# Gated delta attention between two feed-forward layers: seven small multiplications of each slot on VectorE in place of GpSimd

## The chip, the cores and the metric

The program runs on the 8 cores of one Trainium2 chip. Each core has five engines with their own instruction streams: TensorE (PE, matmul), VectorE (DVE), ScalarE (ACT), GpSimd (POOL) and SyncE (SP, which issues DMAs). They synchronise by semaphores. The metric is the device time of the slowest core, in microseconds (us).

## What is computed

The reference is a "macaron" block: half a feed-forward layer, a gated delta-rule attention with 16 heads of width 128, and half a feed-forward layer again. Of the attention, the part around the change is the recurrence over tokens with a decay for each key channel:

```
def step(S, inp):
    q_t, k_t, v_t, g_t, b_t = inp
    S = S * jnp.exp(g_t)[..., None]
    kv = jnp.einsum('bhk,bhkv->bhv', k_t, S)
    delta = (v_t - kv) * b_t[..., None]
    S = S + k_t[..., None] * delta[..., None, :]
    o_t = jnp.einsum('bhk,bhkv->bhv', q_t * scale, S)
    return (S, o_t)
```

The kernel does not step through tokens. It works on chunks of 128 tokens, and within a chunk it needs, for each key channel, the product of the decays `exp(g_t)` over blocks of 2, 4, 8, up to 128 tokens. Those products are what the change is about.

## The kernel before

Each core owns 512 tokens (one tile) of one of two sequences, and computes the state from up to four tiles (its own and those ahead of it). The attention is one pipeline of **slots**. In slot j, six stages work on different tiles: `project` on tile j mod 4, `mix` on the tile of the slot before, then `scores`, `inverse`, `chunks` and `finish`, each one slot further behind. So a head takes four slots. I call them slot 0, 1, 2 and 3, by the tile that `project` works on. They differ: the core's own tile (number 3), which also needs queries, is in `project` and `chunks` in slot 3, in `mix` and `finish` in slot 0, in `scores` in slot 1 and in `inverse` in slot 2. Four heads (16 slots) make one body of a hardware loop; a first body, three turns of the loop and a short tail do all 16 heads, so 64 slots.

The order on each engine is written out by hand: each engine has one loop over the slots with a fixed list of steps, and an instruction waits by `need(...)` until a semaphore has the count that says its inputs are there. An engine works strictly in this order.

The steps that matter here:

- ScalarE's `decays(j)` (L1229) makes the decay of each single token in slot j: a 128x512 tile `decay`.
- GpSimd's `longer_decays(j)` (L748) is the last step of its slot. It multiplies neighbours, 512 columns to 256, these to 128, and so on to 4: seven dependent instructions. The first six results lie in `decay_up`, the last in `chunk_decay`. Each waits for the one before by the semaphore `risen`.
- VectorE ends its slot with `scale_up(j, 6)` (L1564), `decayed_keys` (L1520), in slot 3 also `take_o` (L1618), then `new_state(j, 3)` (L1607), and `features(j)` (L1435 to L1444), which waits for ScalarE's square roots (L1303, L1304) and which GpSimd's `hidden` (L688, L691) waits for.
- VectorE's next slot begins with `turn_n(0)` (L1577), in slot 0 with copies of a head's columns and `finish_var` (L1628 to L1631) that ScalarE's `finish_root` (L1310) waits for, then `scale_up(0)` (L1564 on `decay`, and in slot 1 also L1567 for the queries). `scale_up(0)` is the one reader that waits for `risen`. After it come `pick(0)` (L1537, L1545) and `turn_n(1)` (L1581).
- TensorE's slot begins with `products(0)` (L879), in slot 3 the projection of the queries (L808, L783 into `wide`), `level_x(1)` (L896), which needs `turn_n(0)`, `grow(1)` (L924), which needs ScalarE's copy `take_x(1)` (L1238), `read_state(0)` (L964), and `products(1)` (L879), which needs `scale_up(0)` and `pick(0)`.

Of the kernel before, what the change touches and what calls it, by code (L numbers as in the profile page):

```python
# [25 lines left out]
ALU = mybir.AluOpType  # L26
# [5 lines left out]
NL = 7  # L32
# [39 lines left out]
def need(eng, signal, value):  # L72


    if value > 0:
        eng.wait_ge(signal.sem, value)
# [280 lines left out]
def head_body(nc, sh, d, h, mode, M, PS, Sm):  # L357
# [4 lines left out]
    def tile(stage, j):  # L362
        return (j - LAG[stage]) % NT
# [5 lines left out]
    def own(stage, j):  # L369

        return tile(stage, j) == sh.own

    def runs(stage, j):
        if stage == "tail":

            return mode == "tail" and j >= slots - NU
        if j < 0 or (stage == "finish" and not own(stage, j)):
            return False
        if mode == "first":
            return j >= LAG[stage]  # L380
        if mode == "tail":
            return j < LAG[stage]
        return True

    def sig(name, stage, per, before=None):

        if stage == "tail":
            return Signal(Sm[name], lambda j: per if runs(stage, j) else 0)
        before = per if before is None else before
        return Signal(Sm[name], lambda j: (per if own(stage, j) else before) if runs(stage, j) else 0)  # L390
# [44 lines left out]
    decay = sig("decay", "mix", 1)  # L435
# [6 lines left out]
    scaled = sig("scaled", "scores", 2 * NL, NL)  # L442
    risen = sig("risen", "mix", NL)
# [13 lines left out]
    state = sig("state", "chunks", NU)  # L457
# [75 lines left out]
    def block_decay(i, l):  # L533

        return M["decay"][:, i % 2, :] if l == 0 else M["decay_up"][:, i % 2, doff[l] - TT:doff[l] - TT + dlen[l]]
# [82 lines left out]
    with nc.Block() as block:  # L618
# [28 lines left out]
        def _(pool):  # L647
# [84 lines left out]
                need(pool, from_s, from_s.upto(j - 1))  # L732
                pool.tensor_tensor(keys("mix", j)[:, 1, :], M["q"][:, i % 2, :], block_decay(i, 0), ALU.mult).then_inc(Sm["qp"], 1)

            def longer_decays(j):

                if not runs("mix", j):
                    return
                i = tile("mix", j)
                need(pool, decay, decay.at(j, 1))  # L740
                need(pool, scaled, scaled.upto(j - 1))
                need(pool, state, state.upto(j - 1))
                for l in range(NL):
                    if l:
                        need(pool, risen, risen.at(j, l))
                    halves = block_decay(i, l).rearrange("p (n two) -> p n two", two=2)
                    nxt = block_decay(i, l + 1) if l < NL - 1 else M["chunk_decay"][:, i, :]
                    pool.tensor_tensor(nxt, halves[:, :, 0], halves[:, :, 1], ALU.mult).then_inc(Sm["risen"], 1)  # L748

            for j in range(slots):  # L750
                carry_tokens(j)
                hidden(j)
                weigh_hidden(j)
                squares(j)
                soft_fix(j)
                decayed_q(j)
                fill_blocks(j)
                longer_decays(j)

        @block.tensor  # L760
        def _(pe):
# [616 lines left out]
        def _(dve):  # L1378
# [127 lines left out]
            def softplus(j):  # L1506
# [3 lines left out]
                need(dve, splus, splus.at(j, 1))  # L1510
                dve.tensor_tensor(M["x"][:, :], M["x"][:, :], M["ln"][:, :], ALU.add).then_inc(Sm["splused"], 1)

            def decayed_keys(j):
                if not runs("mix", j):
                    return
                i = tile("mix", j)
                need(dve, decay, decay.at(j, 1))
                need(dve, kc, kc.at(j, 1))
                k = keys("mix", j)[:, 0, :]
                dve.tensor_tensor(k, k, block_decay(i, 0), ALU.mult).then_inc(Sm["kp"], 1)  # L1520
# [155 lines left out]
            for j in range(slots):  # L1676
# [50 lines left out]
                decayed_keys(j)  # L1727
                take_o(j)
                new_state(j, 3)
                features(j)  # L1730

    clear(nc, Sm.values())
# [281 lines left out]
```

## Time and profile before

| | before |
|---|---|
| median of 3 runs | 2440.16 us (2430.9 to 2449.96) |
| the profiled execution's own time | 2421.17 us |
| its span, slowest core (core 5) | 2419.4 us |
| spans of the eight cores | 2402.6 to 2419.4 us |
| mean granted TensorE clock, core 5 | 0.905 |
| busy: PE, DVE, ACT, POOL | 84%, 71%, 60%, 42% |

The span is from the first to the last instruction of the program on a core. A busy share is an average; what counts at a place is which wait ends last there. In a timeline row the columns are start, duration (us), engine, line, operation, out<-in, shape and count, and in brackets the idle time of that engine before the row and what ended it. Durations of instructions that follow each other on VectorE overlap by some 0.07 us.

### The profile page before, as it was taken

The numbers are of one execution on the slowest core, as the hardware profiler recorded it, in microseconds if no ns is written. First come the engines' busy times: TensorE is split into PE (matmuls) and PEld (weight loads), VectorE is DVE, ScalarE is ACT, GpSimd is POOL, SyncE is SP. The second block draws the span as 40 slices with busy tenths as digits, with TensorE's granted clock in tenths as the row PEclk, the third lists the DMA queues.
The fourth block names the chain that finished last, engine by engine and source line by source line (L and its number), as shares of the span: only waits on it lengthen the run. The fifth ranks groups of instructions, "written<-read, shape, count | busy, mean of one in ns | idle before, by whom it ended". The sixth has DMA issues, their size and how long they took to land. (4 is left out here: it accounts for less than half of the span.)

```text
span 2419.4 us, 97699 instructions; the slowest of 8 cores (2402.6 to 2419.4 us)
## 1 busy us (share of the span) xinstructions
PE 2027.0 (84%) x39440; PEld 1292.2 (53%) x39440; DVE 1727.8 (71%) x4996; ACT 1463.1 (60%) x4872; POOL 1004.1 (42%) x1671
## 2 busy tenths in 40 slices
PE   5867898888888888888788888888788888888788
PEld 2434555555555555555555555555555555555543
DVE  5746777677777877776687877687687878777523
ACT  2356666576666666665666666666666666766311
POOL 1034443445345544444345544445344454444300
PEclk9978898899889899988889899999889899989689
DMA  4000000000000000000000000000000000000201
GB/s 136 1 14 17 3 16 4 3 17 3 17 2 18 3 17 3 16 4 3 18 3 17 3 17 3 16 4 3 18 3 17 3 17 3 16 4 3 73 2 39
DMA packets 16300, 34.80 MB, mean 14 GB/s; under 512 B 2528, under 2 KB 5472, under 8 KB 15456
## 3 DMA queue, kind: packets, MB, share of 16 engines
q1 hardware_dynamic: 15552, 27.10, 3.5%
q8 instruction: 320, 5.24, 0.9%
q14 instruction: 140, 1.15, 0.2%
q10 hardware_dynamic: 288, 1.31, 0.1%
HBM read 26.05 MB, written 2.36 MB: 12 GB/s over the span
## 5 line engine op out<-in xcount | busy, mean ns | idle before, releaser
L706 POOL TENSOR_TENSOR h_del<-h_u,h_del 128x512 f32<-128x512 f32 x64 | 81.3, 1270 | 602.9 <-DVE h_del L1504 602.9
L783 PE MATMUL h_ps_kv<-yT,wqkv 128*128 128x512 f32 x512 | 322.3, 764 | 4.5 <-ACT h_keys L1114 4.5
L796 PE MATMUL h_ps_kv<-yT,wqkv 128*128 128x512 f32 x520 | 308.2, 680 | 8.5 <-PEq L84 5.6
L879 PE MATMUL h_ps_prods<-h_keys 128*32 128x16 f32 (+1 forms) x11776 | 236.5, 197 | 73.9 <-DVE h_seen L1545 26.0
L1564 DVE TENSOR_TENSOR h_keys<-h_keys,h_decay_up 128x512 f32<-128x512 f32 x384 | 294.1, 766 | 0.9 <-PE h_ps_prods L879 0.9
L1285 ACT COPY h_w<-h_ps_chain 128x128 f32<-128x128 f32 x256 | 67.4, 263 | 341.8 <-PE h_ps_chain L976 340.2
L879 PEld LDWEIGHTS h_ps_prods<-h_keys 128*32 128x32 f32 x11776 | 187.4, 118 | 134.4 <-issue 60.0
L1398 DVE SCALAR_TENSOR_TENSOR h_keys<-h_raw,h_convw,h_keys 128x512 f32<-128x512 f32 x192 | 173.0, 901 | 17.8 <-ACT h_keys L1114 15.2
L697 POOL TENSOR_TENSOR h_hT<-h_hT,w 128x256 f32<-128x256 f32 x64 | 46.8, 732 | 330.8 <-ACT h_hT L1172 330.8
L783 PEld LDWEIGHTS h_ps_kv<-yT,wqkv 128*128 128x128 f32 x512 | 112.0, 241 | 109.7 <-issue 99.5
L1398 DVE SCALAR_TENSOR_TENSOR h_v<-h_raw,h_convw,h_v 128x512 f32<-128x512 f32 x192 | 141.7, 738 | 35.8 <-ACT h_v L1114 32.8
L688 POOL TENSOR_TENSOR h_hid<-h_feat,w 128x256 f32<-128x256 f32 x192 | 147.4, 768 | 44.1 <-DVE h_feat L1444 31.0
L976 PE MATMUL h_ps_chain<-h_rhs,h_N 128*128 128x128 f32 x512 | 120.3, 317 | 52.2 <-DVE h_rhs L1595 41.7
L985 PEld LDWEIGHTS h_ps_chain<-h_w,h_kT 128*128 128x128 f32 x512 | 92.7, 203 | 133.2 <-ACT h_w L1285 82.0
L985 PE MATMUL h_ps_chain<-h_w,h_kT 128*128 128x128 f32 x512 | 120.7, 320 | 45.5 <-ACT h_w L1285 45.1
L1607 DVE SCALAR_TENSOR_TENSOR h_S<-h_S,h_chunk_decay,h_ps_chain 128x128 f32<-128x128 f32 x240 | 82.6, 344 | 104.0 <-PE h_ps_chain L985 69.1
L896 PE MATMUL h_ps_inv<-h_T,h_near_pairs 32*32 32x16 f32 x8192 | 117.0, 182 | 33.3 <-ACT h_N L1269 12.8
L976 PEld LDWEIGHTS h_ps_chain<-h_rhs,h_N 128*128 128x128 f32 x512 | 83.6, 193 | 106.3 <-DVE h_rhs L1595 70.2
L1595 DVE SCALAR_TENSOR_TENSOR h_rhs<-h_vT,h_beta,h_ps_chain 128x128 f32<-128x128 f32 x240 | 81.7, 341 | 71.2 <-PE h_ps_chain L964 49.4
L896 PEld LDWEIGHTS h_ps_inv<-h_T,h_near_pairs 32*32 32x32 f32 x8192 | 92.3, 109 | 72.5 <-issue 26.6
L748 POOL TENSOR_TENSOR h_decay_up<-h_decay_up 128x128 f32<-128x128 f32 (+4 forms) x320 | 118.9, 372 | 25.1
L1537 DVE COPY_PREDICATED h_near_pairs<-near,h_ps_prods 128x64 f32<-128x64 uint32 x320 | 77.3, 242 | 62.4 <-PE h_ps_prods L879 61.9
(233 smaller groups left out, 5287.0 us busy)
## 6 DMA issues: line engine op xcount, KB each, us to landing
wqkv<-in_wq SPq DMA_DIRECT2D x17, 256.0 KB, 2.7
wqkv<-in_wk SPq DMA_DIRECT2D x17, 256.0 KB, 3.1
wqkv<-in_wv SPq DMA_DIRECT2D x17, 256.0 KB, 4.0
x<-in_x SPq DMA_DIRECT2D x4, 1024.0 KB, 11.9
yT<-in_wo SPq DMA_DIRECT2D x1, 4096.0 KB, 16.5
ffn_w<-in_ffn_w SPq DMA_DIRECT2D x1, 1024.0 KB, 5.8
bwT_kept<-bwT SPq DMA_DIRECT2D x1, 1024.0 KB, 6.0
h_wg2h<-in_wg SPq DMA_DIRECT2D x16, 64.0 KB, 1.9
```

The source lines that it names most:

```text
L688: pool.tensor_tensor(to, M["feat"][:, i % 2, :, c:c + 1].broadcast_to([P, NU, 2 * HID]), wide_of(c), ALU.mult)\
L748: pool.tensor_tensor(nxt, halves[:, :, 0], halves[:, :, 1], ALU.mult).then_inc(Sm["risen"], 1)
L783: mm = pe.matmul(out[:, :], M["wqkv"][:, n % 2, x, t * P:(t + 1) * P], M["yT"][:, t, i * TT:(i + 1) * TT], start=(t == 0), stop=(t == sh.k ...
L796: mm = pe.matmul(PS["kv"][:, :], M["wqkv"][:, n % 2, XK, t * P:(t + 1) * P], M["yT"][:, t, i * TT:(i + 1) * TT], start=(t == 0), stop=(t = ...
L879: mm = pe.matmul(out, M["k"][:, i % 4, u * P + rows.start:u * P + rows.stop], right[:, :, u * per + first:u * per + first + n, 1, :], star ...
L896: mm = pe.matmul(flat(out[q, u * 16:u * 16 + 16], l), near_block(i, l)[q, cols], pairs(T[q, cols], l)[:, :, 0, :], start=True, stop=True)
L976: pe.matmul(PS["chain"][:, P:2 * P], M["N"][:, i % 2, u * P:(u + 1) * P], M["rhs"][:, u % 2, :], start=True, stop=True).then_inc(Sm["wps"], 1)
L985: mm = pe.matmul(PS["chain"][:, 2 * P:3 * P], M["kT"][:, i % 2, u * P:(u + 1) * P], M["w"][:, u * P:(u + 1) * P], start=True, stop=True)
L1398: dve.scalar_tensor_tensor(taps(i, x), M["raw"][:, x, t:t + TT], M["convw"][:, x * TAPS + t:x * TAPS + t + 1], taps(i, x), ALU.mult, ALU.a ...
L1564: dve.tensor_tensor(kk, kk, both_decays(dl, l), ALU.mult).then_inc(Sm["scaled"], 1)
L1595: dve.scalar_tensor_tensor(M["rhs"][:, u % 2, :], v, beta, PS["chain"][:, 0:P], ALU.mult, ALU.add).then_inc(Sm["rhs"], 1)
L1607: dve.scalar_tensor_tensor(new, M["S"][:, u % 2, :], M["chunk_decay"][:, i, u:u + 1], PS["chain"][:, 2 * P:3 * P], ALU.mult, ALU.add).then ...
```

## The change

`longer_decays` moves from GpSimd's list to VectorE's, between `new_state(j, 3)` and `features(j)`. Its waits and its seven multiplications stay as they are.

```diff
@@ gpsimd
-            def longer_decays(j):
-
-                if not runs("mix", j):
-                    return
-                i = tile("mix", j)
-                need(pool, decay, decay.at(j, 1))
-                need(pool, scaled, scaled.upto(j - 1))
-                need(pool, state, state.upto(j - 1))
-                for l in range(NL):
-                    if l:
-                        need(pool, risen, risen.at(j, l))
-                    halves = block_decay(i, l).rearrange("p (n two) -> p n two", two=2)
-                    nxt = block_decay(i, l + 1) if l < NL - 1 else M["chunk_decay"][:, i, :]
-                    pool.tensor_tensor(nxt, halves[:, :, 0], halves[:, :, 1], ALU.mult).then_inc(Sm["risen"], 1)
-
...
                 fill_blocks(j)
-                longer_decays(j)
@@ vector
+            def longer_decays(j):
...
+                    dve.tensor_tensor(nxt, halves[:, :, 0], halves[:, :, 1], ALU.mult).then_inc(Sm["risen"], 1)
+
...
                 new_state(j, 3)
+                longer_decays(j)
                 features(j)
```

VectorE's instructions at the end of a slot 3 and the start of a slot 0 in the loop's body, before; what stands in brackets are the semaphores that the row waits for:

```order
L1520 TENSOR_TENSOR h_keys<-h_keys,h_decay 128x512 [waits h_kc,h_decay]
L1607 SCALAR_TENSOR_TENSOR h_S<-h_S,h_chunk_decay,h_ps_chain 128x128 [waits h_state,h_to_s]
L1435 TENSOR_TENSOR h_root<-h_root 128x4 [waits h_hid,h_roots]
L1444 TENSOR_SCALAR h_feat<-h_cos 128x4
L1577 STREAM_TRANSPOSE h_T<-h_near_pairs 128x128 [waits h_filled,h_x_ready,h_picked]
L1564 TENSOR_TENSOR h_keys<-h_keys,h_decay 128x2x256 [waits h_qp,h_kp,h_risen,h_decay,h_prods]
```

And the same place in the changed kernel, whose line numbers are lower by one here (L1607 is L1606) and by 16 in `features` (L1435 is L1419):

```order
L1519 TENSOR_TENSOR h_keys<-h_keys,h_decay 128x512 [waits h_kc,h_decay]
L1606 SCALAR_TENSOR_TENSOR h_S<-h_S,h_chunk_decay,h_ps_chain 128x128 [waits h_state,h_to_s]
L1510 TENSOR_TENSOR h_decay_up<-h_decay 128x256 [waits h_state,h_scaled,h_decay]
L1510 TENSOR_TENSOR h_decay_up<-h_decay_up 128x128 [waits h_risen]
L1510 TENSOR_TENSOR h_decay_up<-h_decay_up 128x64 [waits h_risen]
L1510 TENSOR_TENSOR h_decay_up<-h_decay_up 128x32 [waits h_risen]
L1510 TENSOR_TENSOR h_decay_up<-h_decay_up 128x16 [waits h_risen]
L1510 TENSOR_TENSOR h_decay_up<-h_decay_up 128x8 [waits h_risen]
L1510 TENSOR_TENSOR h_chunk_decay<-h_decay_up 128x4 [waits h_risen]
L1419 TENSOR_TENSOR h_root<-h_root 128x4 [waits h_hid,h_roots]
L1428 TENSOR_SCALAR h_feat<-h_cos 128x4
L1576 STREAM_TRANSPOSE h_T<-h_near_pairs 128x128 [waits h_filled,h_x_ready,h_picked]
```

The seven now stand ahead of `features`, of `turn_n(0)` and of all of VectorE's next slot; nothing else on VectorE moved. On GpSimd, the end of a slot in the changed kernel, where the seven rows stood between the last two of these three:

```order
L721 COPY h_T<-h_T 32x4x32 [waits h_filled]
L724 COPY h_N<-h_NC 32x4x32 [waits h_filled] x4
L660 COPY h_raw<-h_raw 128x3 [waits h_raw,h_conv,h_filled]
```

GpSimd goes straight on to the next slot's carried tokens (L658, L660) and `hidden`. The lists of TensorE, ScalarE and SyncE are the same as before.

## Rows read from the trace of the kernel before

**Rows 1.** Page, part 1: busy time, share of the span, instructions.

```profile
PE 2027.0 (84%) x39440; PEld 1292.2 (53%) x39440; DVE 1727.8 (71%) x4996; ACT 1463.1 (60%) x4872; POOL 1004.1 (42%) x1671
```

**Rows 2.** Waits of VectorE: us in total, times, longest us.

```profile
DVE h_root L1435 <- ACT h_root L1304: 27.2, 34, 2.8
...
DVE h_keys L1564 <- POOL h_chunk_decay L748: 23.7, 29, 2.4
```

**Rows 3.** VectorE groups by form: shape and count | busy us, mean ns.

```profile
L1537 DVE COPY_PREDICATED h_near_pairs<-near,h_ps_prods 128x64 f32<-128x64 uint32 x320 | 77.3, 242 | 62.4 <-PE h_ps_prods L879 61.9
...
L1412 DVE SCALAR_TENSOR_TENSOR h_sq_hv<-h_ps_wide,h_vT 128x128 f32<-128x128 f32 x256 | 58.5, 284 | 0.0
```

**Rows 4.** Timeline of VectorE, from a slot 1 into a slot 2.

```profile
1377.75 0.41 DVE L1567 TENSOR_TENSOR h_keys<-h_keys,h_decay_up 128x256 f32<-128x256 f32 x1
...
1379.69 0.16 DVE L1435 TENSOR_TENSOR h_root<-h_root 128x4 f32<-128x4 f32 x1 [0.65 <-ACT h_root L1304]
...
1380.45 0.16 DVE L1441 TENSOR_TENSOR h_cos<-sum,h_inv 128x4 f32<-128x4 f32 x1
1380.64 0.20 DVE L1442 COPY h_feat<-h_root 128x4 f32<-128x4 f32 x1
```

**Rows 5.** Timeline of TensorE, the same place.

```profile
1381.32 0.44 PE L896 MATMUL h_ps_inv<-h_T,h_near_pairs 32*32 32x16 f32 x32 [0.17 <-DVE h_T L1577]
```

**Rows 6.** Timeline, VectorE and GpSimd, end of a slot 3.

```profile
1310.78 0.86 DVE L1564 TENSOR_TENSOR h_keys<-h_keys,h_decay_up 128x512 f32<-128x512 f32 x1
1311.57 0.88 DVE L1520 TENSOR_TENSOR h_keys<-h_keys,h_decay 128x512 f32<-128x512 f32 x1
...
1310.49 0.61 POOL L748 TENSOR_TENSOR h_decay_up<-h_decay 128x256 f32<-128x256 f32 x1
```

**Rows 7.** Timeline, ScalarE and TensorE, start of the slot 0 behind it.

```profile
1317.38 0.21 ACT L1310 ACTIVATE h_fsd<-h_fvar 128x4 f32<-128x4 f32 x1 [1.70 <-DVE h_fvar L1631]
...
1318.84 0.45 PE L879 MATMUL h_ps_prods<-h_keys 128*32 128x16 f32 x32 [0.65 <-DVE h_near_pairs L1537]
```

**Rows 8.** Timeline, VectorE and TensorE, from a slot 0 into a slot 1.

```profile
1477.92 0.29 DVE L1441 TENSOR_TENSOR h_cos<-sum,h_inv 128x4 f32<-128x4 f32 x1
1478.33 0.38 DVE L1443 COPY h_feat<-sum 128x4 f32<-128x4 f32 x1
1479.04 0.44 PE L896 MATMUL h_ps_inv<-h_T,h_near_pairs 32*32 32x16 f32 x32 [0.36 <-DVE h_T L1577]
1480.35 0.69 DVE L1564 TENSOR_TENSOR h_keys<-h_keys,h_decay 128x512 f32<-128x512 f32 x1 [1.27 <-POOL h_chunk_decay L748]
1482.72 0.66 PE L879 MATMUL h_ps_prods<-h_keys 128*32 128x32 f32 x32 [1.78 <-DVE h_seen L1545]
```

**Rows 9.** Timeline of VectorE, from a slot 2 into a slot 3.

```profile
1408.58 0.40 DVE L1435 TENSOR_TENSOR h_root<-h_root 128x4 f32<-128x4 f32 x1 [0.69 <-ACT h_root L1304]
...
1415.87 0.75 DVE L1398 SCALAR_TENSOR_TENSOR h_q<-h_raw,h_convw,h_q 128x512 f32<-128x512 f32 x1 [4.52 <-ACT h_q L1114]
```

**Rows 10.** Timeline, VectorE beside GpSimd, at two places.

```profile
1306.34 1.26 POOL L709 TENSOR_TENSOR h_x<-h_x,h_del 128x512 f32<-128x512 f32 x1
1306.50 1.65 DVE L1564 TENSOR_TENSOR h_keys<-h_keys,h_decay_up 128x512 f32<-128x512 f32 x1
...
1343.23 2.10 POOL L724 COPY h_N<-h_NC 32x128 f32<-32x128 f32 x4
1343.45 0.68 DVE L1564 TENSOR_TENSOR h_keys<-h_keys,h_decay_up 128x512 f32<-128x512 f32 x1
```

**Rows 11.** Stretches: length, busy of PE, PEld, DVE, ACT, POOL (count), granted clock, DMA.

```profile
1313.67:1345.01 31.34, 24.99 (x588) 16.50 (x586) 25.61 (x77) 23.71 (x84) 12.73 (x19) 0.99 0.02 5
1443.55:1477.18 33.63, 27.57 (x588) 17.61 (x586) 25.71 (x78) 23.70 (x84) 12.73 (x19) 0.90 0.02 5
...
433.80:464.70 30.90, 27.59 (x584) 17.67 (x584) 22.32 (x66) 20.69 (x71) 14.94 (x24) 0.87 0.01 3
1379.70:1408.60 28.90, 25.40 (x584) 16.99 (x584) 22.16 (x67) 20.82 (x71) 14.92 (x24) 0.94 0.01 3
```

More of the change, by code:

```diff
@@ L1511, in softplus @@
                 dve.tensor_tensor(M["x"][:, :], M["x"][:, :], M["ln"][:, :], ALU.add).then_inc(Sm["splused"], 1)
+            def longer_decays(j):
+                if not runs("mix", j):
+                    return
+                i = tile("mix", j)
+                need(dve, decay, decay.at(j, 1))
+                need(dve, scaled, scaled.upto(j - 1))
+                need(dve, state, state.upto(j - 1))
+                for l in range(NL):
+                    if l:
+                        need(dve, risen, risen.at(j, l))
+                    halves = block_decay(i, l).rearrange("p (n two) -> p n two", two=2)
+                    nxt = block_decay(i, l + 1) if l < NL - 1 else M["chunk_decay"][:, i, :]
+                    dve.tensor_tensor(nxt, halves[:, :, 0], halves[:, :, 1], ALU.mult).then_inc(Sm["risen"], 1)
             def decayed_keys(j):
```

## The prediction

> **What bounds the kernel now.** I read the page first: TensorE is busy 84% of the span, VectorE 71%, GpSimd 42% [rows 1]. No engine is full, and GpSimd is the freest, so taking work from it is worth nothing by itself. What counts is the turn from one slot to the next, because each engine keeps a fixed order and a late first step shifts all of its slot. The list of VectorE's waits shows two that touch this change: for ScalarE's square roots ahead of `features`, 27.2 us in 34 places, and for GpSimd's last multiplication ahead of `scale_up(0)`, 23.7 us in 29 places [rows 2]. The second is what the change can give back, the first is a gap in which the seven can hide. So I read the timelines of the four kinds of turn, which repeat almost exactly from head to head.
>
> **Price of the seven.** No row shows this multiplication on VectorE, so I take neighbours of the same width. 256 columns from two SBUF operands: 0.41 us [rows 4]. 128 columns: 0.28; 64 columns: 0.24, but out of PSUM, so I take 0.22 [rows 3]. Four columns: 0.16 [rows 4]. In between I put 32, 16 and 8 at 0.19, 0.17 and 0.16. Sum 1.59. Each waits for the one before: L1442 starts 0.19 after L1441, which took 0.16 [rows 4], so about 0.03 for each of six steps, together **1.75 us** in a slot. Bounds: all four of 64 to 8 columns at 0.16 and no cost of waiting gives 1.5; all four at 0.24 and the waits gives 2.0. I keep 1.75, since rows of both ends' widths carry it. With 64 slots that is 112 us of VectorE's time; the question is how much of it is on the path.
>
> **Turn by turn.** In the sum I count 16 turns into slot 0, 15 each into slots 1 and 2 and 16 into slot 3.
>
> Into slot 2, VectorE waits 0.65 for the square roots before `features` [rows 4]. The seven fill that gap, and 1.75 - 0.65 = 1.1 is left. TensorE's `level_x(1)` waits for just this: the row is L896, released by VectorE's `turn_n(0)` [rows 5]. Behind it in TensorE's order stand `grow(1)`, `read_state(0)`, `products(1)` and the projections, all of the slot. GpSimd's `hidden` comes later by the same amount. 15 x 1.1 = 16.5 us.
>
> Into slot 0, VectorE has no wait before `features`. It does get something back: with GpSimd's first L748 at 1310.49 running beside them, L1564 and L1520 take 0.86 and 0.88 [rows 6], where the same 128x512 multiplication takes 0.68 elsewhere [rows 10]. That is 0.38 less; but the next step, `take_o`, waits for TensorE's last products of the chunk, so I credit half, 0.2. What is late: `turn_n(0)`, and then `finish_var`, for which ScalarE waits 1.70; ScalarE's copy for `grow(1)` stands behind that, and `products(1)` waits another 0.65 for VectorE's `pick(0)` [rows 7]. So VectorE's chain sets this turn. 16 x 1.55 = 24.8 us.
>
> Into slot 1, the small steps of `features` are stretched beside L748 (0.29 and 0.38 instead of 0.16 and 0.16, [rows 8]), 0.35 in all, so `turn_n(0)` is late by 1.75 - 0.35 = 1.4. TensorE waits for it by 0.36, but what counts comes later: `products(1)` waits 1.78 for `pick(0)` (h_seen), which is behind `scale_up(0)`, and that had waited 1.27 for GpSimd [rows 8]. This wait goes: 1.4 - 1.27 = 0.13. GpSimd's `hidden` now begins just ahead of `scale_up(0)` instead of with it, which may hold it up somewhat; I take 0.3, bounds 0 and 0.7. 15 x 0.3 = 4.5 us.
>
> Into slot 3, 0.69 of the seven lie in the wait for the square roots; the rest delays `turn_n(0)` and `scale_up(0)` by up to 1 us, but VectorE then waits 4.52 for ScalarE's queries, which come out of a long projection that stands ahead of `level_x(1)` on TensorE [rows 9]. Cost 0. Were this cover gone, it would be 16 x 1.06 = 17 us.
>
> GpSimd's freed time and its earlier copies of the carried tokens I cost at nothing: VectorE takes the taps they feed after `pick(0)` anyway, which is not earlier than before.
>
> One rule on ports bears on the first of the seven. With GpSimd's L709 at 1306.34, VectorE's L1564 at 1306.50 took 1.65, that is it ended about 0.55 behind GpSimd's; beside GpSimd's 32-partition copies (L724 from 1343.23) the same took 0.68, the plain price [rows 10]. The copies are what stands beside the seven at the end of a slot 0, so I charge nothing. The Trainium skill (SBUF — State Buffer, section Who interferes with whom) says that a VectorE instruction with two SBUF inputs and a GpSimd one that reads SBUF exclude each other, and the later one waits for the whole of the earlier. By that rule the first multiplication could wait for one copy, 2.10 / 4 = 0.53 us, as an estimate: 15 x 0.53 = 8 us more into slot 1, where the row says 0.
>
> **Clock.** Slots of the same work differ by the granted clock: a slot 0 took 31.34 us at 0.99 and 33.63 at 0.90, a slot 2 took 28.90 at 0.94 and 30.90 at 0.87 [rows 11]; the fall comes right behind the turn, where TensorE has waited. More waiting there may bring more such falls. Of the 12 slots 0 that lie inside a body, 4 kept the clock; I put in one or two of these at 2.3 us, 3 us.
>
> **Sum.** 16.5 + 24.8 + 4.5 + 3 = 49 us (48.8). The profiled execution's own 2421.2 would become 2470; it lies 19 us under the median of the runs. Added to the median: 2440 + 49 = **2489 us**.
>
> **Rivals.**
> - *The clock falls at most turns* (chance 0.15). For it: rows 11. Against: two thirds of the slots 0 fall already. All 4 others at 2.3 and the 10 of 15 slots 2 that kept the clock at their start at 2.0 would be 29 instead of 3, so 2515; with the price at 2.0 (46 turns x 0.25 = 12 us) 2527. The Trainium skill (TensorE: Matmul & The Clock Gate, Part 1) has idleness bring the engine to half rate, which would be this rival.
> - *The slot swallows the delay* (0.18). TensorE is busy 84%; if ScalarE or the chain of the state set the later half of a slot, the late start would be made up. For it: TensorE does wait further on in its slots. Against: those waits are for engines that were themselves released by TensorE's late steps. With half of the 46 us lost that way, 2440 + 23 = 2463, within 1%; with all of it 2440.
> - *Faster, by the freed port* (0.03). The gains without the price are 0.2 into slot 0 and 0.35 + 1.27 at most into slot 1: 16 x 0.2 + 15 x 1.3 = 23 us, giving 2417, if the seven lay wholly in gaps. It needs a price under about 0.6 in a slot, against 1.5 as the least that the rows give, and into slots 0 and 1 VectorE has no gap before `features`.
> - *The forecast* (0.64): between 2464 and 2510.
>
> **How the numbers follow.** The bounds of the price move the 46 turns by about 12 us each way, slot 1's bounds by 6, so the forecast's own span is 2464 to 2510. The swallowed case reaches down to 2440, the clock's up to 2527. I leave out the outer half of the swallowed case and the end of the clock's: range **2452 to 2520**. A measurement of this kernel can tell about 1% from no change, 2416 to 2464. Faster by over 1%: 0.03; slower by over 1%: the forecast and the clock's rival, 0.64 + 0.15 = 0.79; within 1%: 0.18.
>
> **What the profile of the changed kernel would show.** The seven rows on VectorE summing to about 1.75 us from the first's start to `features`; a wrong price shows there at once. No wait of `scale_up(0)` for the multiplications and none, or almost none, for the square roots into slots 2 and 3. TensorE's waits for `turn_n(0)` at L896 longer by about 1.1 into slot 2; ScalarE's wait for `finish_var` longer by about 1.5; into slot 1 `products(1)` at about its old place. L1564 and L1520 at the end of a slot 3 near 0.68. Slot 3 as long as before, slots 0 and 2 longer by 1.6 and 1.1. If slots 0 and 2 keep their lengths though their starts are late, the swallowing is right; if they grow by 3 to 4 us at a lower clock, the clock's rival is.

## The result, and the profile after

The changed kernel took 2512.14 us in the median of 4 runs (2487.11 to 2537.1), the kernel before beside it on the same chip 2439.70 us. In two of the four runs the cores of one half of the chip ran at a lower clock and ended some 60 and 25 us behind the others; without these the ratio is **1.0228, 95% interval 1.0137 to 1.0318**, or 56 us (33 to 78). The profiled execution took 2487.11 us, its slowest core (core 4) 2485.4 us, the other cores 2451.0 to 2481.0. The range of 2452 to 2520 held, and slower by over 1% was the likeliest case; the forecast's 49 us lie 7 us under the measured 56. How the 56 us come about is another matter, as the slots show.

The page of after, part 1, against [rows 1]:

```profile
PE 2061.1 (83%) x39440; PEld 1312.4 (53%) x39440; DVE 1816.4 (73%) x5444; ACT 1461.9 (59%) x4872; POOL 843.4 (34%) x1223
```

VectorE has 448 instructions and 89 us more, GpSimd 448 instructions and 161 us less. TensorE's list is the same but it was busy 34 us longer, at a lower granted clock: 0.893 on this core, 0.905 on the core of [rows 1].

The price, from the groups by form of after (busy us of 64, then mean ns of one, then idle us just before):

```profile
L1510 DVE TENSOR_TENSOR h_decay_up<-h_decay 128x256 f32<-128x256 f32 x64 | 26.7, 417 | 0.0
L1510 DVE TENSOR_TENSOR h_decay_up<-h_decay_up 128x128 f32<-128x128 f32 x64 | 18.7, 292 | 2.2
L1510 DVE TENSOR_TENSOR h_decay_up<-h_decay_up 128x64 f32<-128x64 f32 x64 | 14.7, 230 | 2.2
L1510 DVE TENSOR_TENSOR h_decay_up<-h_decay_up 128x32 f32<-128x32 f32 x64 | 12.3, 192 | 2.2
L1510 DVE TENSOR_TENSOR h_decay_up<-h_decay_up 128x16 f32<-128x16 f32 x64 | 11.2, 175 | 2.2
L1510 DVE TENSOR_TENSOR h_decay_up<-h_decay_up 128x8 f32<-128x8 f32 x64 | 10.7, 167 | 2.2
L1510 DVE TENSOR_TENSOR h_chunk_decay<-h_decay_up 128x4 f32<-128x4 f32 x64 | 10.4, 162 | 2.2
```

Every width is within about 0.01 us of what the prediction had put in, and each of the six steps waits 2.2 / 64 = 0.034 us. From the start of the first to the start of `features` it is 1.75 to 1.78 us at 495 of the 504 turns of the eight cores, and 2.33 us at eight of the others.

From the list of VectorE's waits (total us, times, longest):

```profile
DVE h_root L1419 <- ACT h_root L1288: 4.4, 2, 3.9
```

And two of TensorE's:

```profile
PE h_ps_inv L880 <- DVE h_T L1576: 59.5, 43, 2.5
...
PE h_ps_prods L863 <- DVE h_seen L1544: 13.2, 31, 1.1
```

VectorE's wait for the square roots has gone from 27.2 us in 34 places to 4.4 in 2, and that for GpSimd's last multiplication (23.7 us, [rows 2]) is not in the list any more. In their place TensorE's `level_x(1)` (L880) waits 59.5 us for `turn_n(0)`; before, the same row had this:

```profile
PE h_ps_inv L896 <- DVE h_T L1577: 6.8, 23, 1.6
```

So TensorE waits 53 us more in this row. Not all of it is new. Into slot 0, `level_x(1)` had waited for ScalarE's copy L1269, a row that after does not have any more, and into slot 1 `products(1)` (L863 above, L879 here) waits half as long as before, when these were:

```profile
PE h_ps_prods L879 <- DVE h_seen L1545: 26.0, 31, 1.9
...
PE h_ps_inv L896 <- ACT h_N L1269: 12.8, 11, 1.2
```

All of TensorE's idle time, span less busy time, grew by 32 us (392 to 424). The timeline of after into a slot 0, against [rows 6, 7]. VectorE:

```profile
1328.90 0.68 DVE L1563 TENSOR_TENSOR h_keys<-h_keys,h_decay_up 128x512 f32<-128x512 f32 x1
1329.50 0.68 DVE L1519 TENSOR_TENSOR h_keys<-h_keys,h_decay 128x512 f32<-128x512 f32 x1
...
1331.83 0.42 DVE L1510 TENSOR_TENSOR h_decay_up<-h_decay 128x256 f32<-128x256 f32 x1
...
1333.59 0.16 DVE L1419 TENSOR_TENSOR h_root<-h_root 128x4 f32<-128x4 f32 x1
...
1334.76 0.30 DVE L1576 STREAM_TRANSPOSE h_T<-h_near_pairs 128x128 f32<-128x128 f32 x1
```

ScalarE at the same turn:

```profile
1337.31 0.20 ACT L1294 ACTIVATE h_fsd<-h_fvar 128x4 f32<-128x4 f32 x1 [3.51 <-DVE h_fvar L1630]
```

TensorE at the same turn:

```profile
1335.12 0.62 PE L880 MATMUL h_ps_inv<-h_T,h_near_pairs 32*32 32x16 f32 x32 [2.50 <-DVE h_T L1576]
1338.77 0.42 PE L863 MATMUL h_ps_prods<-h_keys 128*32 128x16 f32 x17 [0.47 <-DVE h_near_pairs L1536]
```

The reader is to see the 1.76 us from 1331.83 to 1333.59, TensorE's wait of 2.50 us behind it, and ScalarE's wait for `finish_var`, 3.51 where it was 1.70. L1563 and L1519 at the end of the slot 3 are back at 0.68 each.

The timeline into a slot 1, against [rows 8]. VectorE:

```profile
1366.44 0.41 DVE L1510 TENSOR_TENSOR h_decay_up<-h_decay 128x256 f32<-128x256 f32 x1
...
1369.90 0.84 DVE L1563 TENSOR_TENSOR h_keys<-h_keys,h_decay 128x512 f32<-128x512 f32 x1
1370.66 0.95 DVE L1566 TENSOR_TENSOR h_keys<-h_keys,h_decay 128x256 f32<-128x256 f32 x1
```

GpSimd beside it:

```profile
1364.67 2.34 POOL L724 COPY h_N<-h_NC 32x128 f32<-32x128 f32 x4
...
1369.57 0.62 POOL L688 TENSOR_TENSOR h_hid<-h_feat,w 128x256 f32<-128x256 f32 x1 [2.18 <-DVE h_feat L1428]
```

And TensorE's `products(1)`:

```profile
1372.54 0.66 PE L863 MATMUL h_ps_prods<-h_keys 128*32 128x32 f32 x32 [0.47 <-DVE h_seen L1544]
```

`scale_up(0)` doesn't wait for GpSimd's results any more, but GpSimd's `hidden` (L688) now runs beside it: over all slots 1 its two multiplications take 0.84 and 0.95 us where they took 0.72 and 0.84. The first of the seven lies within GpSimd's copies (1364.67 to 1367.01) and took its plain 0.41 us.

The timeline into a slot 2, against [rows 4, 5]. VectorE:

```profile
1399.55 0.42 DVE L1510 TENSOR_TENSOR h_decay_up<-h_decay 128x256 f32<-128x256 f32 x1
...
1401.31 0.16 DVE L1419 TENSOR_TENSOR h_root<-h_root 128x4 f32<-128x4 f32 x1
```

TensorE, released by the step behind it:

```profile
1402.86 0.44 PE L880 MATMUL h_ps_inv<-h_T,h_near_pairs 32*32 32x16 f32 x32 [1.11 <-DVE h_T L1576]
```

And into a slot 3, against [rows 9]. VectorE:

```profile
1304.32 0.75 DVE L1382 SCALAR_TENSOR_TENSOR h_q<-h_raw,h_convw,h_q 128x512 f32<-128x512 f32 x1 [3.79 <-ACT h_q L1098]
```

TensorE there:

```profile
1299.34 3.68 PE L767 MATMUL h_ps_wide<-yT,wqkv 128*128 128x512 f32 x8
1302.95 0.44 PE L880 MATMUL h_ps_inv<-h_T,h_near_pairs 32*32 32x16 f32 x32
```

Into slot 2 the gap for the square roots is filled and 1.11 us of waiting are TensorE's. Into slot 3 the long projection covers everything: `level_x(1)` does not wait, and VectorE still waits 3.79 us for the queries.

**Slot by slot.** From here on a slot runs from the end of VectorE's last state update (`new_state(3)`) to the next one. The means are worked out from the timelines of all eight cores: 120 each of slots 1, 2 and 3, 88 of slots 0 inside a body, 24 at a body's end. Length in us, and the granted clock:

| kernel | slot 0 | slot 1 | slot 2 | slot 3 | body's end |
|---|---|---|---|---|---|
| before | 32.92, 0.925 | 33.86, 0.845 | 29.45, 0.930 | 36.17, 0.988 | 39.27 |
| after | 35.28, 0.873 | 33.87, 0.855 | 30.96, 0.910 | 36.41, 0.976 | 39.83 |
| difference | +2.36 | +0.01 | +1.51 | +0.24 | +0.56 |

With 11, 15, 15, 15 and 3 slots on a core that is 26.0 + 0.2 + 22.7 + 3.6 + 1.7 = 54 us; the median of the cores' spans differs by 57 (2412.4 and 2469.4). The time is in slots 0 and 2.

One part of such means is to be read apart from the turns. In ten of the fourteen profiled executions of this document, not in that of before, the granted clock stood at 0.81 on two neighbouring cores at once, for some 159 us each time, broken only by spells of 0.5, and nearly always from 7 to 8 us into a slot 3. In after it was on cores 6 and 7. Without the 12 slots that it touches, slot 3 of after is 36.29 us at 0.982, so half of its 0.24 is this; the other means move by 0.02 at most. Below I give such cleared means where they change a reading.

A late start explains only part of the 2.36 and 1.51: TensorE's `products(1)` comes 1.76 us later in a slot 0 (6.86 instead of 5.10 behind the slot's start), `level_x(1)` 0.93 later in a slot 2 (3.21 instead of 2.28). If a late start stays late to the slot's end, 11 x 1.76 + 15 x 0.93 = 33 us of these two kinds are late starts, and the other 15 to 16 come with a lower clock. In slot 2 this takes the late start at its most: at the full clock throughout only 0.4 of the 0.93 is left at the slot's end (28.35 before, 28.74 after), at 0.94 all of it and more (28.93 and 30.34). So the clock has 15 us or more. Three stretches of after, as [rows 11] has them for before:

```profile
1331.91:1366.52 34.61, 27.61 (x586) 17.55 (x584) 27.26 (x85) 23.59 (x83) 12.61 (x17) 0.89 0.02 4
...
1267.69:1296.34 28.65, 24.27 (x586) 16.32 (x584) 23.81 (x74) 20.66 (x71) 13.40 (x17) 1.00 0.01 3
...
441.12:473.55 32.43, 28.17 (x586) 18.55 (x584) 23.74 (x75) 20.77 (x71) 13.55 (x17) 0.84 0.01 3
```

A mean of 0.89 or 0.84 is a stretch that ran partly at 2.4 GHz and partly at 1.2. Of the 88 slots 0 before, 32 kept the full clock (0.985 or more, mean 31.36 us); after, none does. Where it falls can be read too: in the first 9 us of a slot 0, behind the turn, the clock fell in 51 of the 88 before and in 85 after. Slots 2 part into two kinds: before, 65 of 120 lay near 0.94 (28.9 us), 13 kept the full clock and none was under 0.85; after, 38 keep it and 46 lie under 0.85 (32.5 us).

### The profile page after: what moved, and what is told of

It reads as the page before. It is cut to its first block and busy times, and to the rows that moved or that the text cites. A ratio compares the mean times of both kernels' runs of the same rounds, so it can differ in the third digit from the quotient of the medians.

```text
span 2485.4 us, 97643 instructions; the slowest of 8 cores (2451.0 to 2485.4 us)
## 1 busy us (share of the span) xinstructions
PE 2061.1 (83%) x39440; PEld 1312.4 (53%) x39440; DVE 1816.4 (73%) x5444; ACT 1461.9 (59%) x4872; POOL 843.4 (34%) x1223
## 3 DMA queue, kind: packets, MB, share of 16 engines
HBM read 26.05 MB, written 2.36 MB: 11 GB/s over the span
## 5 line engine op out<-in xcount | busy, mean ns | idle before, releaser
L767 PE MATMUL h_ps_kv<-yT,wqkv 128*128 128x512 f32 x512 | 335.5, 792 | 5.6 <-ACT h_keys L1098 5.6
L780 PE MATMUL h_ps_kv<-yT,wqkv 128*128 128x512 f32 x520 | 303.4, 670 | 10.2 <-PEq L84 5.6
L863 PE MATMUL h_ps_prods<-h_keys 128*32 128x16 f32 (+1 forms) x11776 | 240.8, 199 | 59.3 <-issue 15.6
L1563 DVE TENSOR_TENSOR h_keys<-h_keys,h_decay_up 128x512 f32<-128x512 f32 x384 | 288.1, 750 | 0.9 <-PE h_ps_prods L863 0.9
L1269 ACT COPY h_w<-h_ps_chain 128x128 f32<-128x128 f32 x256 | 67.2, 263 | 362.1 <-PE h_ps_chain L960 360.8
L863 PEld LDWEIGHTS h_ps_prods<-h_keys 128*32 128x32 f32 x11776 | 191.2, 120 | 120.2 <-issue 68.3
L688 POOL TENSOR_TENSOR h_hid<-h_feat,w 128x256 f32<-128x256 f32 x192 | 134.9, 703 | 266.2 <-DVE h_feat L1428 248.5
L880 PE MATMUL h_ps_inv<-h_T,h_near_pairs 32*32 32x16 f32 x8192 | 120.2, 184 | 72.7 <-DVE h_T L1576 59.5
L767 PEld LDWEIGHTS h_ps_kv<-yT,wqkv 128*128 128x128 f32 x512 | 117.6, 252 | 117.4 <-issue 105.7
L1606 DVE SCALAR_TENSOR_TENSOR h_S<-h_S,h_chunk_decay,h_ps_chain 128x128 f32<-128x128 f32 x240 | 82.8, 345 | 100.2 <-PE h_ps_chain L969 65.3
L880 PEld LDWEIGHTS h_ps_inv<-h_T,h_near_pairs 32*32 32x32 f32 x8192 | 94.3, 112 | 112.3 <-DVE h_T L1576 64.3
L724 POOL COPY h_N<-h_NC 32x128 f32<-32x128 f32 x256 | 118.7, 464 | 15.8
```

The costliest lines, as they stand in the source:

```text
L688: pool.tensor_tensor(to, M["feat"][:, i % 2, :, c:c + 1].broadcast_to([P, NU, 2 * HID]), wide_of(c), ALU.mult)\
L724: pool.tensor_copy(inverse_of(j)[quarter(c), :, 32 * c:32 * c + 32], blocks(M["NC"][quarter(c), :])).then_inc(Sm["filled"], 1)
L767: mm = pe.matmul(out[:, :], M["wqkv"][:, n % 2, x, t * P:(t + 1) * P], M["yT"][:, t, i * TT:(i + 1) * TT], start=(t == 0), stop=(t == sh.k ...
L780: mm = pe.matmul(PS["kv"][:, :], M["wqkv"][:, n % 2, XK, t * P:(t + 1) * P], M["yT"][:, t, i * TT:(i + 1) * TT], start=(t == 0), stop=(t = ...
L863: mm = pe.matmul(out, M["k"][:, i % 4, u * P + rows.start:u * P + rows.stop], right[:, :, u * per + first:u * per + first + n, 1, :], star ...
L880: mm = pe.matmul(flat(out[q, u * 16:u * 16 + 16], l), near_block(i, l)[q, cols], pairs(T[q, cols], l)[:, :, 0, :], start=True, stop=True)
```

## The experiments

The theory: the late starts add turn by turn as forecast, into 2 and into 0 with next to nothing into 1 and 3, and the slots behind a late turn lose some more to the clock. Against it: the late starts are made up later in the slot; the lower clock, not the late start, is what costs, and filling TensorE's gaps would bring it back; or the seven cost by their place alone, at the end of the slot.

**One turn at a time.** Three kernels give VectorE the seven only at some turns; at the others GpSimd does them as before. The tile j mod 4 is 3 ahead of a slot 0, 1 ahead of a slot 2, and 0 or 2 ahead of slots 1 and 3.

```diff
 # GpSimd, end of its slot
+                if not (j % NT == 3):       # into0; into2: j % NT == 1; into13: j % NT in (0, 2)
+                    longer_decays(j)
 # VectorE, behind new_state(j, 3)
-                longer_decays(j)
+                if j % NT == 3:
+                    longer_decays(j)
```

Into slot 0 alone:

> The seven on VectorE only at the turn into slot 0 (16 of 64 slots), on GpSimd at the other three turns. Theory (a late VectorE shifts the whole slot, turn by turn): 16 x 1.55 = 25 us plus a few us of clock, so 1.009 to 1.015 of before, slot 0 longer by about 2.2 us as in the changed kernel, slots 1 and 2 as before. Rival 1 (the slot swallows most of a late start): under 10 us, slot 0 longer by under 1 us. Rival 2 (it is VectorE's total work that costs, wherever it stands): a quarter of 55 us, 14 us.

Measured: 2462.41 us against 2429.46, ratio 1.0147 (1.0096 to 1.0197), 36 us. Slot 0: 35.45 us at 0.870, and again no slot 0 of 88 kept the full clock. Slots 1 and 2 are 33.63 and 29.67, slot 3 36.58 at 0.970 (36.41 at 0.979 without the stretches at 0.81 on cores 4 and 5). One slot 0 of this kernel in the view of stretches (columns as in [rows 11]):

```profile
1326.97:1361.72 34.75, 27.83 (x588) 17.74 (x586) 27.34 (x84) 23.70 (x84) 12.60 (x17) 0.89 0.02 5
```

Into slot 2 alone:

> The seven on VectorE only at the turn into slot 2, on GpSimd elsewhere. Theory: 15 x 1.1 = 17 us plus 5 us of clock, 1.006 to 1.010 of before, slot 2 longer by 1.1 to 1.5 us, slots 0 and 1 as before. Rival 1 (swallowed): under 6 us. Rival 2 (total work): 14 us.

Measured: 2448.76 us, ratio 1.0083 (1.0048 to 1.0117), 20 us (12 to 28). Rival 2's 14 us lie inside this interval; that they don't hold is seen in slot 2, where the time is, and in the 36 us (23 to 48) of slot 0. Slot 2: 30.48 us, that is 1.03 longer, at a mean clock of 0.934 (0.930 before); `level_x(1)` is late by the same 0.93 as in after. Slots 0 (32.90), 1 and 3 are as before, and 38 of 88 slots 0 kept the full clock. The mean clock hides the same parting as in after: 49 slots 2 kept the full clock at 28.86 us (28.35 before, so half of the late start is made up in these) and 30 lay under 0.85 at 32.4 us.

Into slots 1 and 3:

> The seven on VectorE only at the turns into slots 1 and 3 (half of them), on GpSimd at the turns into slots 0 and 2. Theory: nearly free, -3 to +7 us, since the wait of 1.27 us for GpSimd goes at the one and VectorE waits 4.5 us behind the other. Rival 2 (total work): half of 55 us, 27 us, 1.011.

Measured: 2457.57 us, ratio 1.0068 (1.0035 to 1.0101), 17 us, more than expected. What the edit touches directly gives 15 x 0.22 = 3 us in slot 1 (34.08 us); a slot 3 at the full clock takes 35.75 us, as before (35.80). The rest is a lower clock in slots 3 (36.82 us at 0.963, 46 of 120 below the full clock where 19 were) and slots 0 (33.32 at 0.906), whose own turn is unchanged. A part of it is the 0.81, on cores 6 and 7: without it slots 3 are 36.64 us at 0.972, 38 of 112 below the full clock, and slots 0 33.26 at 0.913, 7 and 4 us in all. Why these fall is not shown.

The three add up to 36 + 20 + 17 = 73 us, against 56 (33 to 78) with all together. That no slot 0 keeps the full clock follows from the turn into slot 0 alone: it is so in the first and not in the second.

**Is the delay made up?** The seven a second time, behind the first chain and at every turn, is as much delay again with no gap left to hide it.

```diff
                 longer_decays(j)
+                again(j)            # the same seven multiplications, each waiting for the one before
                 features(j)
```

> The changed kernel with the seven multiplications done twice, one chain behind the other, at the same place on VectorE (the second writes the same values again). Theory: no gap ahead of features is left, so the second 1.75 us counts in full at the turns into slots 0, 1 and 2 (46 x 1.75 = 80 us) and is still covered at the turn into slot 3, so 1.055 to 1.065 of before, 80 to 95 us over the changed kernel. Rival (the slot swallows much of a late start): half of it, 40 us over the changed kernel, 1.04.

Measured: 2599.12 us against 2437.58, ratio 1.0688 (1.0615 to 1.0761): 168 us, 112 above the changed kernel's 56, more than expected. `level_x(1)` of slots 0, 1 and 2 is late by 1.99 us more, in slot 3 by nothing, and the slots are 37.80, 36.52, 33.46 and 36.25 us long: 2.5, 2.65, 2.5 and -0.16 more than after. From its list of TensorE's waits:

```profile
PE h_ps_inv L880 <- DVE h_T L1587: 143.5, 45, 4.4
```

And TensorE's timeline into a slot 1, where the first chain had cost next to nothing:

```profile
1437.69 0.62 PE L880 MATMUL h_ps_inv<-h_T,h_near_pairs 32*32 32x16 f32 x32 [3.54 <-DVE h_T L1587]
```

So nothing swallows a late start in slots 0, 1 and 2 once the gaps are used up: each microsecond of it costs 1.26 to 1.33, with the clock (0.828, 0.831 and 0.877 in these slots). Slot 3 keeps its cover even for two chains.

**Does filling the gap bring the clock back?** Idle multiplications on TensorE stand in the wait ahead of `level_x(1)`; their output is never read.

```diff
+                if l == 1 and tile("project", j) in COUNTS:
+                    need(pe, o_out, o_out.upto(j - 1))
+                    for _ in range(COUNTS[tile("project", j)]):
+                        pe.matmul(PS["o"][:, 0:64], M["ident"][:, :], M["ident"][:, 0:64], start=True, stop=True)
```

The first two forms put them on the changed kernel in another part of PSUM (`inv`, behind `picked`, `t_out` and `n_out`), 8, 2 and 4 of them in slots 0, 1 and 2, and then 3 and 4 in slots 0 and 2:

> The changed kernel with idle matmuls on TensorE (into an unused piece of a bank) ahead of level_x(1), where it waits for VectorE: 8 at the start of slot 0, 2 of slot 1, 4 of slot 2; they add work to the reference's and change no result. If the lower clock behind the longer waits is a good part of the loss (rival: the clock), the granted clock of slots 0 and 2 rises from 0.88 and 0.91 to 0.93 or more and the time falls by 10 to 25 us below the changed kernel. If the late VectorE alone is the loss, the time stays within 8 us of the changed kernel, whatever the clock does.

> The changed kernel with fewer idle matmuls ahead of level_x(1) than in the run that filled all three turns, 3 in slot 0 and 4 in slot 2, so that they end before VectorE is ready (added work, no result changed). Theory with a part for the clock: slot 2 at a clock of 0.95 or more and about 30.0 us instead of 31.0, slot 0 not delayed by the filling; 10 to 20 us under the changed kernel, 1.014 to 1.019 of before. If the clock is no part of the loss: within 8 us of the changed kernel, 1.02 to 1.026.

Measured: 2500.29 us (2489.97 to 2537.27) and 2510.38 (2467.08 to 2550.56), beside 2429.46 and 2437.58 for the kernel before; the runs lie too far apart for a ratio. Eight were too many: `level_x(1)` of slot 0 came at 4.26 us instead of 3.21. With three and four the slots 0 are as in after (35.35 us at 0.878), the slots 2 shorter, 29.77 at 0.964. The third form has 8 and 4, in the part `o`:

> The changed kernel with the same kind of idle matmuls, 8 in slot 0 and 4 in slot 2, which here can start as soon as products(0) is done. Theory with a part for the clock: slot 0 goes from 35.3 us at 0.87 towards 33.2 at full clock, slot 2 to 29.8 at 0.96, 25 to 40 us under the changed kernel, 1.007 to 1.013 of before. If the lateness of VectorE alone is the loss: within 8 us of the changed kernel.

Measured: 2488.09 us against 2455.28, ratio 1.0215 (1.0126 to 1.0305), no different from the changed kernel's 1.0228. A slot 0 and a slot 2 of it:

```profile
1345.06:1380.95 35.89, 30.63 (x601) 20.36 (x600) 27.21 (x85) 23.68 (x83) 12.60 (x17) 0.84 0.02 4
1414.59:1444.12 29.53, 25.28 (x594) 17.33 (x592) 23.80 (x75) 20.64 (x71) 13.39 (x17) 1.00 0.01 3
```

Slots 2 do get their clock back (29.86 us at 0.961, 1.1 less than after; 70 of 120 at the full clock), 15 x 1.1 = 16 us. Slots 0 get no shorter: 35.55 us at 0.893. And the three slots at a body's end are 41.57 us, 1.7 longer. The traces show what became of the filled gap in a slot 0. TensorE's timeline in another one, which starts at 2031.83:

```profile
2035.04 0.44 PE L884 MATMUL h_ps_inv<-h_T,h_near_pairs 32*32 32x16 f32 x32 [0.44 <-DVE h_T L1580]
...
2037.59 0.44 PE L912 MATMUL h_ps_acc<-h_near_pairs,h_xl 32*32 32x16 f32 x32 [1.06 <-ACT h_xl L1226]
2038.68 0.63 PE L863 MATMUL h_ps_prods<-h_keys 128*32 128x16 f32 x32 [0.65 <-DVE h_near_pairs L1540]
```

The wait ahead of `level_x(1)` went from 2.39 us in the mean to 0.46, but `grow(1)` (L912) now waits 0.80 where after has 0.08, because ScalarE's copy for it still stands behind `finish_root`, which waits for VectorE's late `finish_var`; `products(1)` (L863) waits 0.56 and comes at 6.86 as in after. The clock of this slot is at 2.4 GHz up to about this point and then falls to 1.2 GHz:

```profile
2031.83:2038.50 6.67, 4.70 (x122) 3.51 (x120) 6.07 (x26) 3.10 (x14) 3.34 (x5) 1.00 0.04 12
2038.50:2041.90 3.40, 3.22 (x35) 1.73 (x36) 3.17 (x9) 0.28 (x1) 1.03 (x2) 0.50 0.00 0
```

So it is in most: of the 85 slots 0 whose clock falls in the first 5.5 us in after, 25 are left, and in 59 it falls between 5.5 and 9 us instead. The clock's share is real in slot 2 and can be had back there; in slot 0 the filling put the fall off to the waits behind it, which it didn't reach, and saved no time. No run filled these as well. The few slots 0 that did keep the full clock in the filled kernels (1 to 4 of 88) took 33.11 to 33.26 us, 1.75 to 1.9 above the 31.36 of before: this is the late start's price at one clock.

The same filling on the kernel before, 5 in slot 0 and 1 in slot 2:

> The kernel before, with idle matmuls on TensorE ahead of level_x(1), 5 of 64 columns in slot 0 and 1 in slot 2, into the bank of the outputs, which is free in these slots (added work, no result changed). Theory with a part for the clock: the granted clock of slot 0 rises from 0.92 to 0.96 or more, slot 0 gets shorter by 1 us towards the 31.4 us that it takes at full clock, 8 to 20 us faster than before, 0.992 to 0.997. If the falls of the clock have another cause: no change or up to 8 us slower.

Measured: 2443.31 us (2432.22 to 2513.69) against 2455.28, whose runs went from 2420.11 to 2531.46; nothing can be said of the time. Slots 0 were 32.08 us (0.84 less), and their clock fell in the first 9 us in 15 of 88, where it had in 51: here the filling left no gap ahead of `level_x(1)` and did bring the clock back, to 0.962 without the stretches at 0.81 (0.925 before). Slots 3 were 37.21 at 0.943 (1.04 more), but most of that is the 0.81, which touched 32 of the 120: the other 88 are 36.47 at 0.985, 0.3 more than before. The body's ends were 42.37 (3.1 more).

**Only the place?** If VectorE is to do the seven, they could stand inside its slot, each level ahead of the `scale_up` that reads it, with a wait level by level in place of the one at `scale_up(0)`.

```diff
+                    longer_decays(j - 1, range(0, 1))
                 scale_up(j, 1)
...
+                    longer_decays(j - 1, range(1, 2))
                 scale_up(j, 2)
...
                 logits(j)
+                    longer_decays(j - 1, range(2, NL))
                 scale_up(j, 3)
                 coefficients(j)
...
                 new_state(j, 3)
-                longer_decays(j)
                 features(j)
```

> The seven on VectorE as in the changed kernel, but each where its result is first read in the next slot: the one of 256 columns just ahead of scale_up(1), the one of 128 ahead of scale_up(2), the other five ahead of scale_up(3), with the wait for them level by level. Theory (the place at the turn is what costs): turn_n(0), scale_up(0) and pick(0) are on time, VectorE's waits further on take up most of the seven, so -15 to +12 us against before. Rival 2 (VectorE's total work costs wherever it stands): 40 to 55 us, about 1.02.

Measured: 2476.45 us against 2437.58, ratio 1.0156 (1.0104 to 1.0209), a miss: 38 us (25 to 51), in which the second rival's 40 and more fits. The turns are as early as before (`products(1)` at 5.10 us in slot 0, 4.01 in slot 2), yet slot 0 is 34.37 us, slot 3 37.49, and at the full clock 36.69. Its timeline of VectorE in a slot 0 shows why:

```profile
1069.68 0.85 DVE L1510 TENSOR_TENSOR h_decay_up<-h_decay_up 128x64 f32<-128x64 f32 x4
1070.56 0.16 DVE L1510 TENSOR_TENSOR h_chunk_decay<-h_decay_up 128x4 f32<-128x4 f32 x1
...
1072.08 0.16 DVE L1465 SCALAR_TENSOR_TENSOR h_coef<-h_beta,h_inv 128x4 f32<-128x4 f32 x1
```

And so does its list of TensorE's waits:

```profile
PE h_ps_wide L829 <- DVE h_coef L1465: 52.7, 61, 1.3
```

The last five, 1.0 us, stand ahead of `coefficients`, for whose result TensorE now waits 52.7 us in 61 slots (6.1 in 22 in after). So the next form moves them behind it:

```diff
                 scale_up(j, 1)
+                    longer_decays(j - 1, range(1, 3))
...
+                    longer_decays(j - 1, range(3, 4))
                 scale_up(j, 4)
...
+                    longer_decays(j - 1, range(4, NL))
                 scale_up(j, 5)
```

> As the spread form, but the second and third multiplication stand right behind `scale_up(1)`, where VectorE's next step then waits for TensorE's products (1.42 us in one slot 0 of the spread form), the fourth ahead of `scale_up(4)` and the last three ahead of `scale_up(5)`, so that none stands between `new_state(1)` and `coefficients`. In the spread form the last five stood there, 1.0 us in a slot, and TensorE waited for what `coefficients` gives (h_coef) 52.7 us in 61 places, where the kernel before has 5.8 us in 18. Theory that the spread form lost its time at that place: the wait for h_coef falls under 15 us, slot 3 at the full clock goes back from 36.69 to 35.8 to 36.1 us, slot 0 from 34.37 to 33.0 to 33.6, and the ratio to the kernel before is 0.997 to 1.007. Theory that VectorE's slot has no free place, wherever the seven stand: another of VectorE's results takes over that wait (h_rhs, h_keys or h_coef over 40 us above the kernel before), slot 3 stays at 36.5 us or more, and the ratio is 1.012 to 1.020.

Measured: 2515.53 us against 2431.60, ratio 1.0354 (1.0322 to 1.0387), worse than either theory had it. The wait for h_coef did go, as the first theory said; from its list of TensorE's waits:

```profile
PE h_ps_chain L960 <- DVE h_rhs L1595: 43.3, 96, 0.8
...
PE h_ps_prods L863 <- DVE h_keys L1564: 19.0, 41, 0.8
PE h_ps_inv L886 <- DVE h_T L1581: 16.3, 43, 1.8
...
PE h_ps_wide L829 <- DVE h_coef L1465: 7.0, 24, 0.9
```

But TensorE waits instead for `scale_up` (19.0 us) and for the later `turn_n` (16.3, where after has 4.2), none of them 40 us by itself. Slot 3 at the full clock is still 36.55 us, only 31 of 120 keep that clock, and slots 0, 2 and 3 have a lower mean clock than in the kernel before (0.855, 0.912, 0.949). The second theory has it right that neither place was free, and wrong in the size. The three placements cost 38, 56 and 86 us, the first two of them not told apart: VectorE is busy 73% of the time in after, and at none of the places tried could it take the seven for nothing.

**The wait alone.** The one thing that the change gives back is `scale_up(0)`'s wait for GpSimd. It can be had without moving the seven, since `scale_up(1)` is the first step that reads what they make:

```diff
                 if l == 0:
                     need(dve, decay, decay.upto(j - 1))
-                    need(dve, risen, risen.upto(j - 1))
...
+                    if l == 1:
+                        need(dve, risen, risen.upto(j - 1))
```

> The kernel before, the seven on GpSimd, with the wait for them moved from scale_up(0), which reads only the decays of single tokens, to scale_up(1), the first that reads a product. Theory: VectorE no longer waits 1.27 us at the turn into slot 1, TensorE's products(1) there comes up to 1.2 us earlier, 8 to 18 us faster, 0.993 to 0.997 of before. Rival (TensorE or ScalarE sets that turn anyway): no change, within 4 us.

Measured: 2436.2 us against 2437.58, ratio 0.9962 (0.9910 to 1.0014). In a slot 1 `products(1)` comes 0.83 us earlier (4.64 instead of 5.47 in the median), and VectorE's `scale_up(0)` doesn't wait for GpSimd; a wait of 0.66 us is left. VectorE's timeline in such a slot 1, where the slot starts at 1353.16:

```profile
1355.64 0.69 DVE L1565 TENSOR_TENSOR h_keys<-h_keys,h_decay 128x512 f32<-128x512 f32 x1 [0.66 <-DVE h_neg_ah L1671]
```

And TensorE's, 4.55 us into the slot, with no wait ahead of it (no bracket):

```profile
1357.71 0.66 PE L879 MATMUL h_ps_prods<-h_keys 128*32 128x32 f32 x32
```

Slots 1 are 33.05 us, 0.81 less, which would be 12 us; slots 0, 2 and 3 are 0.4 to 0.5 longer at a lower clock (0.3, 0.3 and 0.1 without the stretches at 0.81, which touched six of the eight cores), and the whole can't be told from the kernel before. With the idle multiplications of the form for the kernel before added:

> The kernel before with the wait for the multiplications moved to scale_up(1) and the idle matmuls of the run on the kernel before together: a version meant to beat both. Theory: slot 1 shorter by 0.8 us as in the run that moved the wait, slot 0 by 1 us, together 0.985 to 0.992 of before. If the clock does not answer to the idle matmuls: 0.994 to 1.0.

Measured: 2434.51 us against 2455.28, ratio 0.9963 (0.9911 to 1.0015), short of the 0.985 to 0.992 expected and again not told apart. Its profiled execution has slots 0 of 31.98 us and slots 1 of 32.84, and the ends of the bodies at 43.08 take 11 us of it back.

## Why the prediction was right, and where it was not

- **The price, 1.75 us**: measured 1.75 to 1.78. The neighbours of the same width and the 0.03 us for a step gave it.
- **Into slot 2, 15 x 1.1**: TensorE's wait is 1.11 in the row, `level_x(1)` is late by 0.93 in the median, and slot 2 alone cost 20 us (12 to 28) where 16.5 stood in the sum. The way is not the forecast one throughout: at the full clock only half or less is left at the slot's end (28.35 before, 28.86 in that run), and the rest comes from slots that fall to 32.4 us.
- **Into slot 0, 16 x 1.55**: mis-sized. The late start is 1.76 and the credit of 0.2 for L1564 and L1520 was too much: both came back to 0.68 as forecast, but a slot 3 at the full clock is only 0.08 shorter (35.80 to 35.72), since VectorE then waits for TensorE anyway. With the clock, slot 0 alone cost 36 us (23 to 48), where 24.8 stood in the sum.
- **Into slot 1, 15 x 0.3**: `products(1)` is 0.53 later (5.47 to 6.00), within the bounds of 0 and 0.7, partly by `hidden` beside `scale_up(0)`, 0.12 + 0.11 us. The slot is 0.01 longer in after, 0.22 where slots 1 and 3 were tried alone.
- **Into slot 3, nothing**: it holds at the full clock; the 0.24 in the mean come with more slots below it, half of it from the stretches at 0.81.
- **The port**: the row, which gave no charge for the copies, holds (0.41 us in the midst of L724, above). By the rule of the Trainium skill (SBUF — State Buffer, section Who interferes with whom), the first multiplication could have waited for one copy, an estimated 0.53 us; the trace of after does not show it there.
- **The clock, 3 us**: this is the step that failed. By the slots it is 15 to 16 us or more in slots 0 and 2, and 2 more in slot 3 besides the 0.81. I had let one or two slots 0 of the four lose the full clock; all 32 of 88 did, in after and with the turn into slot 0 alone. Slots 2 I had left out. The rival of the falling clock had foreseen all four slots 0 and 10 of 15 slots 2, so it lies between. Filling TensorE's wait raised the clock of slot 2 from 0.91 to 0.96 and that of slot 0 of the kernel before from 0.925 to 0.96; in slot 0 of the changed kernel it put the fall off to the next waits. The Trainium skill has idleness bring TensorE to half rate (TensorE: Matmul & The Clock Gate, Part 1). These traces agree with it.
- **The swallowing** is refuted as a whole by the doubled chain, and true of a half of slot 2 at the full clock. **The faster rival** fell with the price; the wait that it counted on is worth 0.8 us in a slot 1, without a gain of the whole that could be told.

The sum of 49 came near the 56 by luck, because two misses worked against each other: the late starts came to 35 us at most (11 x 1.76 + 15 x 0.93 + 1.7 at the bodies' ends), not 46, and the clock to some 20 us, not 3. The lower end of the forecast's own span, 2464, is 25 us down, where its terms (12, 4.5 and 3) add to 19.

Two things stay open: why slots whose own turn is unchanged fall more often in some kernels even without the 0.81 (slots 0 and 3 with slots 1 and 3 tried alone), and how much of slot 2's time is the late start and how much the clock. That the waits at `grow(1)` and `products(1)` bring the clock down in a filled slot 0 is read from where the falls stand; no run took these waits away.

## What to carry to other kernels

Price a moved step at each kind of turn by what stands behind it in its new engine's order and by the gap ahead of it; the shares of busy time (71% against 42%) say nothing of this, and the 161 us taken off GpSimd gave back no more than a wait of 23.7. A delay on the engine that feeds TensorE also costs TensorE's clock: here half as much again as the late start itself or more, to be counted wherever slots of the kernel before are seen at two clocks. Filling one of TensorE's waits can leave the next one for the clock to fall at, as in slot 0 of the changed kernel. A wait belongs at the first step that reads the data: moving the wait took it off the path of slot 1 without moving any work, though the whole gained nothing that could be told.

## What was not expected of the hardware

More delay made some slots keep the clock better: with the seven into slot 2, 49 of 120 slots 2 ran at the full clock throughout, where 13 had, while 30 fell under 0.85, where none had; the mean stayed at 0.93. And there is the clock of 0.81 on two neighbouring cores at once. In the filled kernel before it stood on cores 0 to 5, a pair at a time; a stretch of it on core 0, at 0.81 from end to end (columns as in [rows 11]):

```profile
339.00:400.00 61.00, 56.70 (x1178) 38.72 (x1178) 48.21 (x136) 43.44 (x150) 21.50 (x33) 0.81 0.06 17
```

The 32 slots 3 that it touched took 39.27 us where the others took 36.47, in one and the same execution, and the mean of all looked like the price of an edit that had not touched them. What calls it up was not tried. So a slot's clock in such a kernel is to be read as a spread over many slots and cores, with this value apart, not from one row or one mean.
